# Interleaved column blocks in the query tiles, and stacked high and low halves in the last rows of the down-projections

### What is the reference?

```python
x = x + 0.5 * ffn(layernorm(x))
x = x + attn(layernorm(x))
x = x + 0.5 * ffn(layernorm(x))

def ffn(x):                      # shared MLP (J = 704) + 8 experts (I = 176), top 2 of 8, capacity 640 rows
    gate, up = split(x @ shared_w_up_gate)
    shared = (silu(gate) * up) @ shared_w_down            # (T, 704) @ (704, 256)
    ...                                                    # route tokens to buf (8, 640, 256)
    gate, up = split(einsum('ecd,edm->ecm', buf, w_up_gate))
    out_buf = einsum('eci,eid->ecd', silu(gate) * up, w_down)   # 176 rows contracted

def attn(x):                     # b = 8, t = 256, h = 16, dh = 128
    q = (x @ Wq + bq).reshape(b, h, t, dh)                 # a head's queries: 16 tokens x 16 column blocks
    k = (x @ Wk + bk).reshape(b, t, h, dh).transpose(0, 2, 3, 1)
    v = (x @ Wv + bv).reshape(b, t, h, dh).transpose(0, 2, 1, 3)
    w = softmax(q k / sqrt(dh) + causal mask)
    return (w v) @ Wo + bo
```

### What does the change do?

Queries: `at_q_full` holds a tile with its two column blocks interleaved (token outside, block inside), so that the copies into `at_q_hi` and `at_q_lo` read it in order and write pairs of adjacent elements, 16 elements apart; the bias addition writes every second element instead.

Down-projections: the last rows' high part (48 or 64 rows) lies in partitions 0 and up of one tile, its low part in partitions 64 and up of the same tile; the weights' last rows are loaded twice, to both halves. Two matmuls of 128 rows (`stacked2`: by the weights' high and low part) replace the three of 48 or 64 rows; they add the product low x low. The unused rows of the expert's tile are set to zero once. The shared weights' low and high parts are each made in one instruction instead of two.

```diff
+def stacked2(nc, out, stationary, moving, last, **kw):
+
+    m_hi, m_lo = moving
+    nc.tensor.matmul(out, stationary, m_hi, start=False, stop=False, **kw)
+    return nc.tensor.matmul(out, stationary, m_lo, start=False, stop=last, **kw)
...
+        TAIL = sb("ex_tail", [P, CAP], F32R)
...
-        EH = [[m[:, i * CAP:(i + 1) * CAP] for i in range(2)] for m in (H.hi, H.lo)]
+        EH = [m[:, 0:CAP] for m in (H.hi, H.lo)]
+        LO = P // 2
...
+                if q < JF:
+                    ins = matmul3(nc, o, pair(H, slice(0, m), cols), pair(SD, slice(0, m), q),
+                                  q == 0 and a % 2 == 0, False, skip_group_check=True)
+                else:
+                    ins = stacked2(nc, o, H.hi[:, cols], pair(SD, slice(None), q), a % 2 == 1, skip_group_check=True)
...
-            sub_rounded(nc.vector, H.lo[0:m, hcols(q)], HF[0:m, q % 2, :],
-                        H.hi[0:m, hcols(q)]).then_inc(s_hlo, 1)
+            lo = H.lo[:, hcols(q)] if q < JF else H.hi[LO:P, hcols(q)]
+            sub_rounded(nc.vector, lo, HF[0:m, q % 2, :], H.hi[0:m, hcols(q)]).then_inc(s_hlo, 1)
...
-                sp.dma_start(raw_wd[0:IR, 1, :], src[P:I, :]).then_inc(s_ewd, 16)
+                for z in range(2):
+                    sp.dma_start(raw_wd[z * LO:z * LO + IR, 1, :], src[P:I, :]).then_inc(s_ewd, 16)
...
+            nc.gpsimd.memset(TAIL[:].bitcast(F32), 0.0).then_inc(s_tail, 1)
...
-                split_hi(EH[0][z % 2][0:m, cols], HF[0:m, z % 2, 0:HALF]).then_inc(s_ehhi, 1)
+                to = EH[0] if z % 2 == 0 else TAIL
+                split_hi(to[0:m, cols], HF[0:m, z % 2, 0:HALF]).then_inc(s_ehhi, 1)
...
-                sub_rounded(nc.vector, EH[1][z % 2][0:m, cols], HF[0:m, z % 2, 0:HALF],
-                            EH[0][z % 2][0:m, cols]).then_inc(s_ehlo, 1)
+                hi, lo = (EH[0][:, cols], EH[1][:, cols]) if z % 2 == 0 else \
+                         (TAIL[0:IR, cols], TAIL[LO:LO + IR, cols])
+                sub_rounded(nc.vector, lo, HF[0:m, z % 2, 0:HALF], hi).then_inc(s_ehlo, 1)
...
-                    for i, m in enumerate((P, IR)):
-                        ins = matmul3(nc, o, (EH[0][i][0:m, s * P:(s + 1) * P], EH[1][i][0:m, s * P:(s + 1) * P]),
-                                      pair(WD, slice(0, m), i), i == 0, i == 1)
-                    ins.then_inc(s_edn, 1)
+                    rows = slice(s * P, (s + 1) * P)
+                    matmul3(nc, o, (EH[0][:, rows], EH[1][:, rows]), pair(WD, slice(None), 0), True, False)
+                    stacked2(nc, o, TAIL[:, rows], pair(WD, slice(None), 1), True).then_inc(s_edn, 1)
...
-        q_full = lambda r: QF[:, r % QS, :].rearrange("p (c b i) -> p c b i", c=QC, b=2 * NW)
-        q_cols = lambda q, r: q[:].rearrange("p w b (i c) -> p c (w b) i", c=QB)[:, r * QC:(r + 1) * QC]
+        q_full = lambda r: QF[:, r % QS, :].rearrange("p (i c) -> p i c", c=QC)
+        q_cols = lambda q, r: q[:].rearrange("p w b (i c) -> p (w b i) c", c=QB)[:, :, r * QC:(r + 1) * QC]
...
-                nc.vector.tensor_tensor(QF[:, r % QS, :].rearrange("p (c t) -> p c t", c=QC),
+                nc.vector.tensor_tensor(q_full(r).rearrange("p i c -> p c i"),
                                         bank(bank_of(query_tile(0) + r)).rearrange("p (c t) -> p c t", c=QC),
```

More of the change, by code:

```diff
@@ L288, in ffn_block @@
         s_ex_pad = sem("ex_pad")
+        s_tail = sem("ex_tail_zero")
         s_ewu, s_ewd, s_xe = sem("ex_wu_raw"), sem("ex_wd_raw"), sem("ex_rows")
@@ L302, in ffn_block @@
         bank = lambda b, n=CHUNK, p=P: ps[0:p, b * CHUNK:b * CHUNK + n]
-        EH = [[m[:, i * CAP:(i + 1) * CAP] for i in range(2)] for m in (H.hi, H.lo)]
+        EH = [m[:, 0:CAP] for m in (H.hi, H.lo)]
+        LO = P // 2
+        assert IR <= LO and JR == LO
         hcols = lambda q: slice(q % HS * CHUNK, (q % HS + 1) * CHUNK)
@@ L338, in pe_down @@
                 cols = slice(q % HS * CHUNK + a * P, q % HS * CHUNK + (a + 1) * P)
-                ins = matmul3(nc, ps[:, 4 * CHUNK + a * D:4 * CHUNK + (a + 1) * D], pair(H, slice(0, m), cols),
-                              pair(SD, slice(0, m), q), q == 0 and a % 2 == 0, q == NJ - 1 and a % 2 == 1,
-                              skip_group_check=True)
+                o = ps[:, 4 * CHUNK + a * D:4 * CHUNK + (a + 1) * D]
+                if q < JF:
[3 more added lines that the diff above has]
+                    ins = stacked2(nc, o, H.hi[:, cols], pair(SD, slice(None), q), a % 2 == 1, skip_group_check=True)
             ins.then_inc(s_dn, 1)
@@ L410, in _ @@
                          ).then_inc(s_wd_raw, 16)
-            sp.dma_start(raw_dn[0:JR, JF, :], w["shared_w_down"][JF * P:J, :]).then_inc(s_wd_raw, 16)
+            for z in range(2):
+                sp.dma_start(raw_dn[z * LO:z * LO + JR, JF, :], w["shared_w_down"][JF * P:J, :]).then_inc(s_wd_raw, 16)
             if fill_xbuf:
@@ L474, in _ @@
             up_lo(1)
-            pool.wait_ge(s_sd_hi, 2)
-            sub_rounded(nc.gpsimd, SD.lo[:, 0:JF, :], raw_dn[:, 0:JF, :], SD.hi[:, 0:JF, :]).then_inc(s_sd_lo, 1)
-            sub_rounded(nc.gpsimd, SD.lo[0:JR, JF, :], raw_dn[0:JR, JF, :], SD.hi[0:JR, JF, :]).then_inc(s_sd_lo, 1)
+            pool.wait_ge(s_sd_hi, 1)
+            sub_rounded(nc.gpsimd, SD.lo[:], raw_dn[:], SD.hi[:]).then_inc(s_sd_lo, 1)
             ln.inverse_root(nc.gpsimd, C, 2)
@@ L543, in slot @@
                 if k == 0:
-                    act.wait_ge(s_wd_raw, 32)
-                    split_hi(SD.hi[:, 0:JF, :], raw_dn[:, 0:JF, :]).then_inc(s_sd_hi, 1)
-                    split_hi(SD.hi[0:JR, JF, :], raw_dn[0:JR, JF, :]).then_inc(s_sd_hi, 1)
+                    act.wait_ge(s_wd_raw, 48)
+                    split_hi(SD.hi[:], raw_dn[:]).then_inc(s_sd_hi, 1)
                     up_hi(2)
@@ L568, in weights_down @@
             def weights_down(e):
-                act.wait_ge(s_ewd, 32 * (e + 1))
+                act.wait_ge(s_ewd, 48 * (e + 1))
                 act.wait_ge(s_edn, 1 + ST * e)
@@ L613, in _ @@
             rows(0)
+            act.wait_ge(s_tail, 1)
             with act.Fori(0, E - 1) as e:
@@ L787, in _ @@
             rows(0)
+            dve.wait_ge(s_tail, 1)
             with dve.Fori(0, E - 1) as e:
@@ L882, in slot @@
                 if k == 2:
-                    pe.wait_ge(s_sd_lo, 2)
+                    pe.wait_ge(s_sd_lo, 1)
                     pe.wait_ge(s_rank, 6 + 1)
```

### What did one profiled run look like?

The page is one execution under the profiler, slowest core; times in us unless marked ns, Lnnn a source line. Parts: engine busy times, 40 slices in busy tenths (PEclk is TensorE's granted clock), DMA queues, the critical chain, the costliest instruction groups (busy, mean ns, idle before and its releaser), DMA issues. The chain is left out here.

```text
span 1135.3 us, 22041 instructions
## 1 busy us (share of the span) xinstructions
PE 1032.4 (91%) x6849; PEld 925.5 (82%) x6849; DVE 713.9 (63%) x1865; ACT 625.4 (55%) x1467; POOL 380.6 (34%) x407
## 2 busy tenths in 40 slices
PE   5989999947899999999999989999999699799995
PEld 4878988746798988988989989989899578788884
DVE  7744453668667667676676676766766685454364
ACT  4335663223676665676666657656666433465521
POOL 4762232736441150311233102412112267222173
PEclk9998999978899999999999999999999899899998
DMA  9324542332210111000110000100010312445243
GB/s 315 112 101 138 159 137 71 97 110 92 74 38 1 39 58 36 37 37 37 55 37 37 37 0 37 55 37 28 9 38 1 96 43 98 134 137 165 77 127 96
DMA packets 83285, 86.17 MB, mean 76 GB/s; under 512 B 15345, under 2 KB 68897, under 8 KB 83233
## 3 DMA queue, kind: packets, MB, share of 16 engines
q1 hardware_dynamic: 66592, 58.25, 16.6%
q0 software_dynamic: 6144, 16.79, 4.6%
q10 hardware_dynamic: 10496, 10.49, 2.7%
HBM read 42.51 MB, written 26.21 MB: 61 GB/s over the span
## 5 line engine op out<-in xcount | busy, mean ns | idle before, releaser
L1188 POOL TENSOR_SCALAR at_weights<-at_weights,at_rsum 128x128 f32<-128x128 f32 (+1 forms) x128 | 96.6, 767 | 450.2 <-DVE at_rsum L1371 450.1
L1266 ACT ACTIVATE at_weights<-at_weights,at_neg_max 128x128 f32<-128x128 f32 (+1 forms) x256 | 113.7, 451 | 2.8 <-DVE at_neg_max L1364 2.8
L1375 DVE SCALAR_TENSOR_TENSOR at_headT_lo<-ps,at_bias,at_headT_hi 128x512 fp32r<-128x512 f32 x64 | 48.1, 751 | 83.6 <-ACT at_headT_hi L1289 83.6
L1283 ACT ACTIVATE at_q_hi<-at_q_full 128x512 fp32r<-128x512 f32 x64 | 72.1, 1127 | 51.5 <-DVE at_q_full L1384 51.5
L349 ACT ACTIVATE f_silu<-ps 128x512 f32<-128x512 f32 (+1 forms) x48 | 28.7, 599 | 120.0 <-PE ps L43 120.0
L41 PE MATMUL ps<-at_xT_hi,at_wq_hi 128*128 (+1 forms) x256 | 77.7, 304 | 14.4 <-DVE at_k_lo L1375 7.8
L770 DVE TENSOR_TENSOR f_prod<-f_silu,ps 128x320 f32<-128x320 f32 x64 | 31.3, 489 | 85.8 <-PE ps L43 56.3
L514 POOL DMA_INDIRECT f_gathered<-expert_out,f_gather_ix_all x64 | 68.9, 1077 | 41.5 <-DMA expert_out<-f_ex_out 22.6
L1261 ACT ACTIVATE at_weightsT_hi<-ps 128x384 fp32r<-128x384 f32 x128 | 55.9, 490 | 45.3 <-PE ps L1543 45.3
L41 PE MATMUL ps<-at_weightsT_hi,at_v_hi 128*128 128x256 f32 (+1 forms) x256 | 68.7, 268 | 11.7 <-DVE at_q_lo L52 11.2
L1364 DVE CUSTOM_DVE_ANT_0 at_weights<-ps,causal 128x128 f32<-128x128 f32 (+1 forms) x256 | 76.1, 353 | 3.4 <-PE ps L43 2.9
(11 more groups left out here) (182 smaller groups left out, 3628.2 us busy)
## 6 DMA issues: line engine op xcount, KB each, us to landing
f_ex_rows<-expert_in SPq DMA_DIRECT2D x16, 640.0 KB, 4.4
expert_out<-f_ex_out ACTq DMA_DIRECT2D x16, 640.0 KB, 3.3
at_xT_pair_hi<-at_xT_hi SPq DMA_DIRECT2D x16, 512.0 KB, 3.1
at_xT_pair_lo<-at_xT_lo SPq DMA_DIRECT2D x16, 512.0 KB, 3.8
expert_in<-zeros SPq DMA_DIRECT2D x2, 2560.0 KB, 17.1
f_raw_wu<-in_L_ffn_w_up_gate SPq DMA_DIRECT2D x32, 128.0 KB, 2.5
f_raw_up<-n_L_ffn_shared_w_up_gate SPq DMA_DIRECT2D x8, 320.0 KB, 4.1
x<-in_L_attn_x SPq DMA_DIRECT2D x4, 512.0 KB, 6.0
```

The lines of the kernel that those rows point to most:

```text
L1188: nc.gpsimd.tensor_scalar(PR[:, u, 0, cols], PR[:, u, 0, cols], RS[:, u, 0, t:t + 1], None, ALU.mult).then_inc(s_norm[0], 1)
L1266: nc.scalar.activation(PR[:, u, b, cols], PR[:, u, b, cols], ACT.Exp, bias=NM[:, u, b, t:t + 1], scale=-1.0, accum_out=SUM[:, b, t:t + 1]) ...
L1283: nc.scalar.activation(q_cols(Q.hi, r), q_full(r), ACT.Copy).then_inc(s_pr_hi, 1)
L1375: nc.vector.scalar_tensor_tensor(out=lo, in0=bank(b), scalar=bias, in1=hi.bitcast(F32), op0=ALU.add, op1=ALU.subtract).then_inc(s_pr_lo, 1)
```

### What were the times without the change?

| what | value |
|---|---|
| time, median of 3 runs (lowest to highest) | 1143.32 us (1138.36 to 1149.6) |
| profiled execution: its time, its span | 1137.06 us, 1135.3 us |
| mean granted TensorE clock | 0.966 of 2.4 GHz |
| TensorE matmul busy (share of the span) | 1032.4 us (91%) |
| VectorE, ScalarE, GpSimd busy | 713.9, 625.4, 380.6 us |
| `at_q_hi`, 128x512, 64 times, mean of one (ScalarE) | 1127 ns |
| `at_q_lo`, 128x512, 64 times, mean of one (VectorE) | 1152 ns |
| `at_q_full`, 128x512, 64 times, mean of one (VectorE) | 691 ns |
| `f_hidden_hi`, 128x512, adjacent columns, mean of one (ScalarE) | 626 ns |
| `f_hidden_lo`, 128x512, adjacent columns, mean of one (VectorE) | 684 ns |
| TensorE idle, ended by VectorE's `at_q_lo` | 14.7 us in 8 waits |
| TensorE idle, ended by `at_q_full` | 5.4 us in 13 waits |

### What did the forecast say?

TensorE was taken to pace the expert loop, VectorE the queries until TensorE takes over. Experts 29, shared 5 and queries 20 made 54 us, less a few for waits 50: 1093 us, between 1077 and 1113 with 8 chances in 10.

### Faster or slower?

Change in run time: -4.4%.

The changed kernel took 1093.49 us (median of 4 runs, 1092.35 to 1095.85), the kernel before 1146.46 us (1138.36 to 1155.98): ratio 0.9555, 95% interval 0.951 to 0.96. Measured once more beside the kernel before on one chip it took 1093.36 against 1142.7 us, ratio 0.9546 (0.947 to 0.9621).

The account below looks back on a forecast made before the run.

Parts of the forecast that it names:

- The queries' term: Attention's queries: VectorE falls from 1.83 to about 1.4 us a tile, TensorE then paces; 2.8 us a round, 20 us.
- The experts' term: Expert loops: next up-projection waits for the xT low part; 14 experts gain about 1.7 us, each layer's last 2.5: 29 us.
- The cost of a switch: TensorE in the down-projections: each switch between tall and short tiles costs 0.2 us; the change removes all switches.
- The shared term: Shared down-projection: 8 short groups each lose 4 x 0.12 plus a 0.4 us switch pair; 5 us, some inside other waits.
- the discount: Whole kernel: a few us taken off the 54 us sum for waits surfacing behind those removed, leaving 50 us.
- The side on which it could have been slower: Queries' bias addition rises from 691 to about 1150 ns, pairs gain nothing, ScalarE bounds experts: 1168 us; over 1% slower 0.01.

### Why the time came out as predicted, and where a step was wrong

The kernel took 1093.5 us where 1093 was predicted, but the total is nearer than its terms, by luck: one was half of what was forecast, another a quarter more.

**Main cause.** The larger part of the gain is the queries' cheaper copies. With the query layout alone, a profiled execution was 26.8 us shorter than that of the kernel before (1108.5 against 1135.3 us, granted clocks 0.968 and 0.966), and the five runs' median was 1117.47 against 1137.69 us. With the stacked tiles alone the median was 1126.56 us, so by either measure the queries are the larger part (20.2 against 11.1 us by the medians, 26.8 against 11.7 by the spans); the medians of the parts give 31.3 us together and the whole 44 to 53. The parts' executions had granted clocks of 0.948 to 0.968 and the whole's 0.961 to 0.968, which explains some of that gap; the rest stays open. With the two copies walking the same tiles block by block, and all else as in the change, they took 1148 and 1136 ns again instead of 731 and 674, TensorE waited 15.0 us for them again instead of 1.9, and the kernel took 1123.5 us. So the cost was accesses 64 bytes apart one after the other: for ScalarE's copy its writes; VectorE's also reads one operand in that step, which wasn't separated. The Trainium skill's "SBUF — State Buffer", section "Specifications (TRN2)", gives SBUF lines of 16 bytes that want two accesses each for full bandwidth; the traces agree: single elements 64 bytes apart 1152 ns, pairs 731, adjacent columns 684, and the bias addition, with two elements to a line, stays at 691.

**The queries' term: mechanism right, size too small.** The prediction said that VectorE paced the queries at 1.83 us a tile, that pairs would bring it to about 1.4, that TensorE would then set the pace, and that this is worth 2.8 us a round and 20 us in all. Measured: 1.44 us a tile, 3.0 us a round (21.0 us in seven), and 4.7 us at the attention's start, 25.7 us together. The rounds' gain holds in every trace: 568.6 to 569.8 us in the five with cheap copies, 590.8 to 597.3 in the three without. The start's is unsure. Of its 4.7 us the layout alone gave only 1.6 (40.6 against 42.2 us), and the same cheap copies took 37.5, 37.7, 37.8 and 39.7 us in the four traces that also have the stacked tiles; why one execution waits longer here than another was not isolated.

**The experts' term: the failed step.** The prediction said that the next up-projection would be held only by the low part of the transposed rows, which "hangs on ScalarE's chain after the previous up-projection", so that an expert gains 1.7 us and the loops 29 us. The pace of the matmuls came as forecast (an output tile 0.58 us against 1.10), but an expert's period fell only from 11.86 to 11.32 us, and the loops gave 14.0 us. The step left out another chain: in its order of work GpSimd waits for an expert's output to land before it makes the low part of the next expert's down weights, and the down-projection waits for that. Before, this had slack; with the down-projection 2.5 us shorter the ring of down-projection, output copy, transfer, low part and next down-projection became the longest, and its transfer grew from 3.3 to 5.3 us. With that wait moved one step later in GpSimd's order the period was 10.28 us, 1.58 below before, the loops gave 24.7 us instead of 14.0, and the kernel took 1081.9 us against 1093.4. That is where most of the missing 15 us had gone. It also shows the forecast's own limit to be right once the ring is open: the rows' low part ended 0.11 us after the last output copy that TensorE needed, and the gain of 1.58 us an expert is near the 1.7 of the prediction. The profile puts that wait down to ScalarE's copies, but to one that the matmul doesn't need. As to why the transfer grew, the changed kernel's own trace has a comparison: in the loop, where loads of the next rows and up weights run beside it, it took 5.3 to 5.7 us once the pace had settled; in the last two experts of each layer, where no load is left, it took 3.3 to 3.4 as before. The loads of the up weights grew as well, from 2.5 to 4.1 us (medians). So the overlap of the two goes with the slower transfer; no run moved a load to test it.

**The cost of a switch: right here, for too broad a reason.** The prediction charged 0.2 us to "each switch between tall and short tiles". With the stacked tile read over 112 rows between tiles of 128 there is no such cost (0.59 us an output tile, 1094.0 us). It arises between 128 and 48 rows. The Trainium skill's "TensorEngine Tiling (Array Packing)", section "Key Properties", says that changing the tiling mode drains the engine, and its "Available Configurations" have modes of 128, 64 and 32 rows. If 48 rows run in the mode of 64 and 112 in that of 128, which is my reading of it, the traces agree: the weight load that changes to 48 rows comes 0.32 us after the one before it, others 0.11 to 0.12. Short tiles are not slower as such: in a run of twelve matmuls of 64 rows the pace is 0.11 to 0.12 us, but for the two distances around the change (0.21 and 0.22).

**The shared term and the discount.** The shared down-projection was put at 5 us; the stretches of the two layers outside the experts gave 5.0. That the numbers meet shows little: with the query layout alone and the shared down-projection as before, the same stretches were 3.9 us shorter, so differences between executions are as large as the term. The 4 us taken off for surfacing waits stood for what was really 15.

**Why the total fits.** Errors offset each other: the experts' term came out 15 us short, the queries' 5.7 over, 4 us had been taken off, and the median started from was high. At nearly equal clocks (0.966 and 0.967) the change is worth 44.7 us, by these terms 25.7 + 14.0 + 5.0. The forecast took 50 off the median of 1143.32, and that median lies above the profiled execution's 1137.06 us: the kernel before has runs at a granted clock of 0.944 to 0.948 that take 1153 us, while the changed kernel's eight lay at 0.961 to 0.968. The medians thus differ by 49 to 53 us. The side on which it could have been slower, a bias addition made dearer by writing every second element, did not happen: it took 691 ns as before.

### What carries over to other kernels?

When an operation is wide and its writes are single 4-byte elements far apart, change the order or the layout so that two neighbours are written one after the other; one step of interleaving gave nearly all of what adjacent columns would give. Tiles of 48 rows between full ones cost TensorE more than their own matmuls (two changes of 0.2 us beside 0.35 us), and stacking a high and a low part to one full tile removes a matmul and the switch. Before counting on a shorter stage in a loop, follow every ring that passes through it, also through engines with much idle time: a wait that stands early in such an engine's order of work is free until the loop gets shorter, and moving it cost nothing here. Where the profile names who ended a wait for several things, check against the kernel which of them the instruction needs.

### What did the runs show that was not expected?

- A change of height costs TensorE nothing between 128 and 112 rows (0.12 us from matmul to matmul), but 0.2 us between 128 and 48 or 64.
- GpSimd was busy for 35% of the span and yet held the expert loop: it was idle for 85.5 us in 12 waits (7.1 us on average, 8.1 at most) ahead of the down weights' low part. Moving one wait was worth 11.5 us, nearly as much as the 14.0 us that the change brought to both expert loops.
- The granted clock differs between executions of one kernel even where the work is the same: the attention rounds took 590.8 us at 1.00 in most stretches and 597.3 us with several at 0.98, which is as large as some parts of the change.
